# Issue order of the matmuls for the two halves of the array in an attention group

### What is the reference?

```python
f = einsum('kc,bcn->bkn', w1, x) + b1          # 16 features
energy = einsum('bkn,bkm->bnm', f, f)
attention = softmax(energy, axis=-1)
x2 = x + 0.1 * einsum('bcm,bnm->bcn', x, attention)
# then a 3x3 convolution of sign(x2) with binarized weights,
# a batch norm over (b, h, w), and the residual x2
```

### What does the change do?

In the groups of the main part (n from 0), the `scan` unit is issued first, then the first `energy`, the first bottom `attend`, the second `energy`, and from there bottom and top take strict turns, the bottom one `attend` ahead, until the second `scan`, which stands between the top `attend` of i = 4 and that of i = 5. Only the first half of the channels (c = 0) gets the shifted order; c = 1 stays as it was. The second `energy` now stands behind the waits for `ph_done` or `p_done`, for `xl_done`, and at g = 0 for `top_done` and `bot_done`. The order inside each half of the array is the same as before. The groups ahead of the main part (n < 0) issue `scan` before both `energy`.

```diff
-                if 0 <= e < NG:
-                    energy(e, 0)
                 if u < UH:
                     scan_wide(u)
                 elif u < NG:
                     scan(2 * u)
                 if 0 <= e < NG:
-                    energy(e, 1).then_inc(e_done, 1)
+                    energy(e, 0)
+                    if n < 0:
+                        energy(e, 1).then_inc(e_done, 1)
...
-                        for i in range(6):
-                            if c == 0 and i == 4:
-                                pe.wait_ge(pl_done, n + 1)
-                            bot = attend(t, g, c, i, 1)
-                            top = attend(t, g, c, i, 0)
-                            if i == 5 and c == 0 and g == G - 1:
+                        if c == 0:
+                            bot = attend(t, g, c, 0, 1)
+                            if e < NG:
+                                energy(e, 1).then_inc(e_done, 1)
+                            for i in range(1, 6):
+                                if i == 4:
+                                    pe.wait_ge(pl_done, n + 1)
+                                bot = attend(t, g, c, i, 1)
+                                top = attend(t, g, c, i - 1, 0)
+                            if u < NG:
+                                scan(2 * u + 1)
+                            top = attend(t, g, c, 5, 0)
+                            if g == G - 1:
                                 bot.then_inc(acc_done, 1)
                                 top.then_inc(acc_done, 1)
-                            if i == 5 and c == CT - 1:
-                                bot.then_inc(av_done, 1)
-                                top.then_inc(av_done, 1)
-                    if c == 0 and UH <= u < NG:
+                        else:
+                            for i in range(6):
+                                bot = attend(t, g, c, i, 1)
+                                top = attend(t, g, c, i, 0)
+                            bot.then_inc(av_done, 1)
+                            top.then_inc(av_done, 1)
+                    if c == 0 and n < 0 and UH <= u < NG:
                         scan(2 * u + 1)
```

### Where does the old version spend its time?

How to read it: one execution, slowest core, us unless ns; L and a number is a source line. 1 busy time by engine, 2 the same in 40 slices (tenths; PEclk the granted TensorE clock), 3 DMA queues, 4 the chain that set the end, 5 groups by cost and what they waited for, 6 DMA issues and landing times. The chain is left out here.

```text
span 1942.1 us, 39991 instructions
## 1 busy us (share of the span) xinstructions
PE 1877.6 (97%) x15232; PEld 1652.0 (85%) x15232; DVE 1708.2 (88%) x2373; ACT 1417.2 (73%) x2787; POOL 886.7 (46%) x616
## 2 busy tenths in 40 slices
PE   6899999999999999999999999999999999999991
PEld 2799999999999999999999999999998999864440
DVE  6788988899998888999998888899989898757788
ACT  4777777778877777788877777788777777653335
POOL 4544444444444444444443444444444444259941
PEclk7899999999999999999999999999999999999996
DMA  7111211011211111022112010111010002335019
GB/s 223 35 44 58 65 32 44 32 65 65 71 48 56 56 41 41 32 74 92 60 49 70 32 49 22 48 62 62 32 33 33 30 33 79 108 118 220 1 45 388
DMA packets 57518, 133.37 MB, mean 69 GB/s; under 512 B 9840, under 2 KB 9840, under 8 KB 56432
## 3 DMA queue, kind: packets, MB, share of 16 engines
q1 hardware_dynamic: 57232, 130.71, 19.6%
q10 hardware_dynamic: 96, 0.10, 0.0%
HBM read 84.45 MB, written 33.62 MB: 61 GB/s over the span
## 5 line engine op out<-in xcount | busy, mean ns | idle before, releaser
L837 POOL CAST Ph<-P 128x1024 fp32r<-128x1024 f32 x496 | 702.8, 1417 | 915.8 <-ACT P L548 915.8
L559 ACT ACTIVATE scw<-scw,nb 128x512 f32<-128x512 f32 (+1 forms) x988 | 656.1, 664 | 280.1 <-DVE nb L650 279.9
L650 DVE TENSOR_REDUCE nb<-scw 128x1 f32<-128x512 f32 (+1 forms) x988 | 682.2, 691 | 146.8 <-PE scw L437 140.7
L455 PE MATMUL accb<-Ph,xh 64*128 64x512 f32 x2048 | 807.8, 394 | 1.3 <-ACT tb L569 1.3
L455 PE MATMUL acct<-Ph,xh 64*128 64x512 f32 x2048 | 800.0, 391 | 0.0
L455 PE MATMUL accb<-Ph,xl 64*128 64x512 f32 x2048 | 795.8, 389 | 0.0
L455 PE MATMUL acct<-Ph,xl 64*128 64x512 f32 x2048 | 795.5, 388 | 0.0
L660 DVE TENSOR_TENSOR Pl<-P,Ph 128x1024 fp32r<-128x1024 f32 x512 | 627.3, 1225 | 19.1 <-ACT Ph L553 14.6
L455 PE MATMUL acct<-Pl,xh 64*128 64x512 f32 x2048 | 632.5, 388 | 0.0
L455 PE MATMUL accb<-Pl,xh 64*128 64x512 f32 x2048 | 628.8, 387 | 0.0
L548 ACT ACTIVATE P<-ee 128x1024 f32<-128x1024 f32 x512 | 526.2, 1028 | 92.6 <-PE ee L428 83.6
(11 more groups left out here) (174 smaller groups left out, 1277.2 us busy)
## 6 DMA issues: line engine op xcount, KB each, us to landing
wk<-xt SPq DMA_DIRECT2D x32, 512.0 KB, 4.0
xres<-x SPq DMA_DIRECT2D x32, 512.0 KB, 3.6
x<-xres SPq DMA_DIRECT2D x32, 512.0 KB, 2.7
xr<-x SPq DMA_DIRECT2D x24, 512.0 KB, 8.7
out<-xr SPq DMA_DIRECT2D x24, 512.0 KB, 4.5
R<-rd SPq DMA_DIRECT2D x32, 256.0 KB, 3.1
xn<-x SPq DMA_DIRECT2D x16, 512.0 KB, 12.8
An<-x SPq DMA_DIRECT2D x12, 512.0 KB, 5.7
```

What stands on the lines that cost most here:

```text
L455: return pe.matmul(to[:, :], w[rows, g * GM + k, c * 128:(c + 1) * 128], p[rows, s, k * QC:(k + 1) * QC], start=g == 0 and i == 0, stop=g ...
L559: nc.scalar.activation(to, to, ACT.Exp, bias=nb[:, t % 2, w:w + 1], accum_out=bsum[:, t % 2, w:w + 1]).then_inc(bsum_done, 1)
L650: nc.vector.tensor_reduce(nb[:, t % 2, w:w + 1], of, AX.X, ALU.max, negate=True).then_inc(nmax_done, 1)
L837: nc.gpsimd.tensor_copy(Ph[:, e % RP, :], P[:, e % 2, :]).then_inc(ph_done, 1)
```

### How long did it take before?

| | |
|---|---|
| time, median of 3 runs | 1943.92 us (1941.16 to 1945.89) |
| profiled execution, own time | 1943.9 us |
| profiled execution, span | 1942.1 us |
| PE busy | 1877.6 us (97%) |
| DVE busy | 1708.2 us (88%) |
| ACT busy | 1417.2 us (73%) |
| POOL busy | 886.7 us (46%) |

### What was expected?

TensorE was taken to bound the attention stage, at 3.24 us a group. Strict turns were to save 0.01 to 0.02 us a group, 5 to 10 us over 512 groups, with nothing for new waits: 1937 us, range 1920 to 1957.

### What happened to the run time?

New time over old: 1.0015, so close to no change.

| | before | changed |
|---|---|---|
| median of 17 runs | 1943.92 us | 1947.75 us |
| lowest to highest | 1941.08 to 1948.37 | 1944.42 to 1949.54 |
| ratio, 95% interval | | 1.0015 (1.0009 to 1.0022) |
| profiled execution, span | 1942.1 us | 1945.9 us |

The changed kernel is slower by 0.15% by the ratio, some 3 us; the two medians lie 3.8 us apart. This is small, but the interval does not touch 1.

The account below looks back on a forecast made before the run.

Parts of the forecast that it names:

- What bounds the stage: Attention stage: TensorE sets the pace, 3458 matmuls in 400 us at full granted clock; VectorE next, busy 365.28 us.
- What can be won is what those seams cost: Where two groups meet and at the second scan: strict turns save 0.01 to 0.02 us a group, 5 to 10 us over 512.
- The evidence for that cost: At one seam, bottom half to the scan and next attend: 0.60 us for two turns, where two plain ones take about 0.46.
- The seven top turns of 0.227 us each: Top turns ahead of the energy, 1.59 us; if every turn took 0.227 to 0.229, a group would take 3.18 to 3.21 us.
- The new waits should be over by then; I give them nothing: Ahead of the second energy: waits for Ph and, at 32 tile starts, free accumulators; Ph is made two groups ahead, cost nothing.
- The strongest way to the other side: Slower half spacing, or late second energy delaying ScalarE: 0.03 us a group more, 1959 us; slower by over 0.2%: chance 0.28.

### Why was the prediction wrong?

The prediction was 1937 us, in a range of 1920 to 1957; 1947.75 us lies in the range, but on the other side of the 1943.92 us of before. A change of less than 0.2% either way had been given a chance of 0.22.

**The main cause.** In the second group of each tile the scan waits for ScalarE's sum. The change issues it ahead of the first energy, so the energy's weights, which used to load while the scan waited, load behind it. The two energies of that group start 326 ns apart in place of 234, at each tile start. The scan itself comes later too: its weights load 112 ns after the end of the sum in place of 51, and the bottom half needs 665 ns for two turns there in place of 604; no run parts these two effects of the scan's place. With the old order (energy, scan, energy, then the attends) put back at the start of that group alone, 32 groups of 512, and the changed order kept in all others, the kernel took 1943.38 us, where the kernel before took 1945.58 us beside it: ratio 0.9992 (0.9983 to 1.0001), against 1.0015 for the whole change. With the scan left in front there and only the second energy moved up, it stayed at 1.0014 (1.0005 to 1.0023).

**What bounds the stage: right.** TensorE does, at full granted clock, and no matmul was added.

**"What can be won is what those seams cost", 5 to 10 us: this step failed.** The prediction supposed that two matmuls of the same half next to each other in the issue order (a seam) cost time, and that strict turns win it back. Ordinary groups gain nothing: their median period is 3226 ns in both kernels, and everything outside the first group, the tile starts and the slow groups (those in which the bottom half takes 3293 ns) sums to 1552.6 and 1552.7 us. Two same-half matmuls next to each other in the issue order cost nothing as long as no wait stands among them. Each half takes its next matmul when its last is through with its turn, and one half can run ahead of the other: in tile 1 of the kernel before, the distance from the bottom's first attend to the top's grows from 0.22 to 0.63 us, more than two turns, with the bottom at 3200 ns a group and the top at 3227, both undisturbed. With the attends issued two bottom, two top in the kernel before, so that turns are broken all along, the time was the same (1945.88 against 1945.58 us, ratio 0.9998, 0.9987 to 1.0009).

**The evidence for that cost was misread.** The prediction took a bottom half with 0.27 us to the scan and 0.33 us to the attend behind it for an ordinary seam. It was the second group of tile 16, and ScalarE's row in the kernel before shows what the scan had waited for, with an end at 905.57 + 0.22 = 905.79 against the scan's start at 905.84:

```profile
905.57 0.22 ACT L559 ACTIVATION_READ_ACCUMULATOR scw<-scw,nb 128x1 f32 x1
```

So the row that was to show the gain showed the wait that made the loss. In all later groups of a tile the same two bottom turns take 459 ns (median), about two plain ones. The seven top turns of 0.227 us each that the prediction read were no evidence for a shorter group either: the energy's turns take 0.24 us in both orders, and the median group came to 3.226 us, not 3.18 to 3.21.

**"The new waits should be over by then; I give them nothing": right as far as it was tried, blind to the wait that mattered.** The waits meant were those that the second energy now stands behind, for `Ph` and, at a tile's start, for free accumulators. With the energies put back ahead of the accumulator waits in the first group of each tile the ratio stayed at 1.0014, and with the second energy ahead of all of them in the second group as well. Outside the second groups the energies stand 233 to 241 ns apart in both orders. The wait that cost was an old one, the scan's, which now had an energy behind it.

**The strongest way to the other side** named a slower spacing of the halves, or a second energy made late by the new waits, which delays ScalarE. The rise is smaller than the 1959 us given there. The second energy is indeed late in the second group of a tile, but by the scan in front of the first energy, not by those waits; whether ScalarE passed the delay on, no run shows.

**The sizes.** In the two profiled executions the attention stage grew by 5.0 us: 1.7 at the tile starts (the bottom half's periods from the first to the second group of a tile), 2.1 from 31 more groups at a bottom period of 3293 ns, and 1.2 in the first group, where the clock rose later. Then 1.0 us came back after the attention, and this goes with the order: from the last attend to the end it is 207.6 to 207.8 us in the three traces with the old order, and 206.7 to 207.0 us in the five with the changed one. It comes behind the last matmul, 168.5 us after the last attend in all eight, and its cause stays open. The clock's part does not go with the order: a second trace of the changed kernel had 4.7 us in the first group in place of 5.4, and the three traces with the old order had 4.2, 5.2 and 5.6. How many groups are slow differs from one execution of the same kernel to the next, and may depend on the order as well: four traces with the changed order and the stall in the second groups had 51, 101, 88 and 54 of them, the kernel before 20, the same with paired attends 30, and the changed order without the stall none. But the kernel before with the changed order only at the start of the second groups, which has the stall too (its tile starts sum to 2.9 us more than before), also had none. It took 1946.18 us against 1945.24 us, ratio 1.0008 (0.9999 to 1.0017), so the stall alone is not shown to make the whole loss. The numbers would fit if it took the changed order and the stall together to bring more of them; with one trace each this is not shown, and what sets a tile off into that state stays open.

### What carries over to other kernels?

Where two parts of the array work from one issue stream, do not expect gains from perfect turns; find the waits. A matmul that may wait should stand behind those of the other half that are ready, so that their weights load meanwhile. And before a long row is taken for the typical one, find out which iteration it belongs to: the second group of a tile is not any group.

### What did the runs show of the hardware?

- **The halves run from one stream, but not in its order.** In the kernel before, the scan is issued behind the first energy, and in its trace, in group 15 of tile 17, it starts 0.23 us ahead (at 1002.74 against 1002.97 us). The Trainium skill, "TensorE: Matmul & The Clock Gate", section "The mechanism", has matmuls start and end strictly in program order; these two, one in each half, start in the other order, and the measurement decides. The same section lets a weight load for other rows be pulled ahead of running matmuls. The traces agree, up to a wait: in the second group of tile 3 of the kernel before, the energy's weights load at 224.11, when the last top attend starts. In the changed kernel that attend starts at 225.32, but the scan's weights load at 225.50, after its wait, and the energy's behind them, at 225.54.
- **A turn costs more than its columns at full clock, and not at half.** At the half clock turns were 427 ns; 512 columns at 1.2 GHz make 426.7. At the full clock half of all turns took 226 to 230 ns, and few less than 226, against the 213.3 that 512 columns make at 2.4 GHz; energies took 234 to 240.
- **Bottom periods come in steps.** With the same matmuls a group took 3200 ns while the scans read one of the two `T` buffers and 3226 with the other, and in runs of up to some 30 groups with that other one (images 1 and 3) it took 3293. No run of 3293 ns was seen in images 0 and 2. What makes the steps is not known.
- **The moment of the clock's rise differs between executions, with a price.** Granted clock, the column behind the last bracket, before:

```profile
64.00:66.00 2.00, 2.00 (x13) 1.55 (x12) 1.43 (x2) 1.82 (x5) 0.78 (x1) 0.60 0.04 8
66.00:68.00 2.00, 2.00 (x20) 1.67 (x18) 0.88 (x2) 0.93 (x3) 0.34 (x1) 1.00 0.00 0
```

and in the changed kernel:

```profile
64.00:66.00 2.00, 2.00 (x12) 1.66 (x12) 1.34 (x2) 1.66 (x3) 0.94 (x1) 0.50 0.00 0
66.00:68.00 2.00, 2.00 (x14) 1.66 (x11) 0.69 (x1) 0.78 (x2) 0.24 (x1) 0.50 0.00 0
```

In the 2 us ahead of these rows PE was busy 1.89 us before and 1.29 us in the changed kernel. Over eight traces, of both orders and mixed ones, the rise came between 65.6 and 71.4 us, and the first group took 4.2 to 5.6 us by where it fell in it.
